# A preactivation attention block on one core: low products last at the image seams, weight waits by group, other orders at four seams

## The chip, the core and the metric

One core of one Trainium2 chip runs the whole program. The metric is the device time of one execution in microseconds (us); lower is better. The engines are named as in the profile: PE (TensorE; PEld is its weight load), DVE (VectorE), ACT (ScalarE), POOL (GpSimd) and SP (SyncE, which issues the transfers here).

## The reference

Two images of 512 channels and 64 x 64 pixels (N = 4096) are group-normalized in 32 groups and go through an attention block with 256 inner channels, which is added back to the input. Everything is fp32.

```
xf    = _gn(x).reshape(b, c, n)
g_vec = mean(softmax(xf, axis=2) * xf, axis=2)
kv_in = concat([broadcast(g_vec), xf], axis=1)
q = _proj(_proj(xf, q_w1, q_g1, q_b1), q_w2, q_g2, q_b2)
k = _proj(_proj(kv_in, k_w1, k_g1, k_b1), k_w2, k_g2, k_b2)
v = _proj(kv_in, v_w, v_g, v_b)
attn = softmax(einsum('bcn,bcm->bnm', q, k) * 256 ** -0.5)
ctx  = einsum('bnm,bcm->bcn', attn, v)
out  = x + _proj(ctx, o_w, o_g, o_b)
```

`_proj` is a 1x1 convolution (a matrix product over channels), a gain and a bias for each output channel, and a ReLU. The half of each key and value weight that meets g_vec is the same for every pixel, so it enters as a bias.

## The kernel before

**Products.** Each fp32 operand of a large product is split into a high part (a cast to fp32r) and a low part (value minus high part), and a product is three: high times high, high times low, low times high. `linear` (matmuls at line 849, in `three`) writes them for one group of 128 output channels: per group of 128 input channels the three in turn, all into one PSUM bank. A group of q1, k1 or the first image's blocks is therefore 12 matmuls of 512 columns, one of q2, k2, a score block or the output projection 6. ACT makes the high parts of weights and of the first channel group of x, POOL the high parts of the other three groups; DVE makes the low parts.

**Stages of an image.** The 4096 pixels are 8 blocks of 512 (`NBLK`), or 32 attention tiles of 128 queries (`TPB` = 4 per block).

- *Statistics.* The first image is loaded by SP block by block (one transfer of 1 MB for each block, all 8 in a row, then four small constants, the query weights and the key and value weights). DVE takes statistics per block (line 1423), then means, variances and `rstd` follow with two small PE products. The second image's statistics are taken during the first image's attention.
- *Queries.* `q1` (first layer) and `q2` (second layer) over the 8 blocks. For each block ACT applies the ReLU into `lin` (L607), makes `h_hi` (L595), DVE makes `h_lo` (`q1_low`, L1095) and the next block's `x_lo` or `x_lo_odd` (`x_low_block`, L1073). In between ACT takes exponentials for the global vector and DVE multiplies and sums them (`global_sum`, L1157), two of 1024 elements per block. POOL multiplies the value weights by their gain during this stage (`gain_values_weights`, L290). The low parts of the key and value weights (`w_lo`) are made on DVE group by group in `input_weights_low` (L1164) in the last four blocks, and those of the second key layer in `keys_weights_low` (L1171).
- *Junction.* PE waits for all the low weights (`wkv_split`), then takes the first block's `k1`, the last block's `q2`, and two small products with the global vector `g_vec` (L1026, L1029) into PSUM banks 7 and 6. DVE turns these into `k_bias` and `v_bias` (L1388 to L1391), and only then ACT may apply the ReLU of the first key block, and DVE goes on with `kv_block`.
- *Keys and values.* Per block `values_k2`: four value tiles (`values`, 12 matmuls of 256 columns each) and the second key layer, then `k1` of the next block. x comes again from DRAM in halves (`x_blk`); DVE makes its low half in `x_low_half` (L1081).
- *Attention.* For each tile of 128 queries PE computes 8 score blocks; DVE copies them out with a row maximum (L1192) and turns the exponentials (L1217 is the negated maximum), ACT takes the exponentials in four chunks (`exponential`, L682), SP moves the turned chunks by DMA into `pt_raw` (L454), ACT casts each chunk to `pt_hi` (`pt_high`, L690), POOL makes `pt_lo` (L315), and PE takes the context in four chunks (L918 and L922). The pipeline runs one tile ahead: ACT's `step` takes the exponentials of tile t+1 around the chunk casts of tile t.
- *Output.* For each block of 512 queries, four groups of output channels: six matmuls (`project_out`), ReLU on ACT (L711), residual added by POOL (`add_residual`, L270) from `x_res`, store by SP (`store_out`), which also loads residuals 2 and 3 after the stores of 0 and 1. `x_res` and `y_out` have two places each; the last block has two more outputs in `y_last`.

**The seam between the images** is `last_step` of the first image on every engine. It overlaps the last tile and the last output projection with the second image's coefficients, the split of its query weights (ACT `q2_weights_high` L572, then `q1_weights_high` L577; DVE `q_weights_low` L1088) and its first block's `x_hi` and `x_lo`. PE takes `q1` of the second image's block 0 there, its first output group, then the last context tile's transposes (`turn_context`, L932), its second output group, and then the four output projections. At the head of the program the same `q1` stands directly behind the coefficients.

**What sets the order.** Nothing is scheduled by a tool: every engine has its own list, written out by hand, and engines meet at semaphores that are waited for by count. An instruction that waits holds up all that stand behind it on its engine.

## Time and profile before

| what | value |
|---|---|
| median of 3 runs | 1966.88 us (1965.58 to 1970.52) |
| profiled execution | 1970.8 us |
| its span | 1968.9 us, 31,014 instructions |
| mean granted TensorE clock | 0.996 |
| PE busy | 1894.3 us, 96% of the span |
| DVE, ACT, POOL busy | 1180.2 us (60%), 896.6 (46%), 915.1 (46%) |

The span runs from the first to the last instruction of the profiled execution; its own time lies 1.9 us above, and all places in the program below are given in microseconds from the span's start. The first image's queries begin at about 40, its keys at 118, its attention at about 260; the seam lies at 990 to 1015, and the second image's attention ends with the span.

### The profile page before, as it was taken

The numbers are of one execution on the slowest core, as the hardware profiler recorded it, in microseconds if no ns is written. First come the engines' busy times: TensorE is split into PE (matmuls) and PEld (weight loads), VectorE is DVE, ScalarE is ACT, GpSimd is POOL, SyncE is SP. The second block draws the span as 40 slices with busy tenths as digits, with TensorE's granted clock in tenths as the row PEclk, the third lists the DMA queues.
The fourth block names the chain that finished last, engine by engine and source line by source line (L and its number), as shares of the span: only waits on it lengthen the run. The fifth ranks groups of instructions, "written<-read, shape, count | busy, mean of one in ns | idle before, by whom it ended". The sixth has DMA issues, their size and how long they took to land.

```text
span 1968.9 us, 31014 instructions
## 1 busy us (share of the span) xinstructions
PE 1894.3 (96%) x9656; PEld 1607.6 (82%) x9656; DVE 1180.2 (60%) x2269; ACT 896.6 (46%) x1334; POOL 915.1 (46%) x528
## 2 busy tenths in 40 slices
PE   2989999999999999999979999999999999999998
PEld 1778888888888888888867888888888888888886
DVE  7976675565656565565669667555455555555552
ACT  1754344444344444444458444444434444444443
POOL 1535434444443444444465562454545344444344
PEclk9999999999999999999999999999999999999999
DMA  6122155555454545555762222554444444444443
GB/s 243 43 86 73 50 123 129 132 122 140 105 144 101 144 112 140 121 139 127 215 210 69 92 80 46 118 131 108 126 112 117 107 123 101 123 115 119 119 120 104
DMA packets 223147, 232.75 MB, mean 118 GB/s; under 512 B 21504, under 2 KB 189696, under 8 KB 223104
## 3 DMA queue, kind: packets, MB, share of 16 engines
q1 hardware_dynamic: 223104, 232.23, 44.8%
q8 instruction: 21, 0.34, 0.1%
q14 instruction: 22, 0.18, 0.0%
HBM read 72.76 MB, written 25.17 MB: 50 GB/s over the span
## 4 chain that ended last, share of the span: by engine, by line
PE 85%; DVE 7%; issue 3%; SPq 2%; DMA 2%; POOL 1%; ACT 1%; POOLq 0%; DVEq 0%; ACTq 0%
PE ps L849 51%; PE ps L918 22%; PE ps L922 11%; DVE e_img L1157 1%; SPq L454 1%; DVE x_lo L1073 1%; DVE x_lo_odd L1073 1%; DVE h_lo L1095 1%; DMA x_img<-in_x_dram 1%; PE ps L932 1%; DVE max_part L1328 1%; SPq L396 0%; POOL pt_lo L315 0%; DMA w_raw<-in_w_proj_dram 0%; DMA pt_raw<-probs 0%
## 5 line engine op out<-in xcount | busy, mean ns | idle before, releaser
L315 POOL TENSOR_TENSOR pt_lo<-pt_raw,pt_hi 128x1024 fp32r<-128x1024 f32 x256 | 619.6, 2436 | 781.4 <-ACT pt_hi L690 781.2
L1192 DVE TENSOR_SCALAR_CACHE_REDUCE probs<-ps 128x512 f32<-128x512 f32 x512 | 350.9, 690 | 510.9 <-PE ps L849 502.6
L918 PE MATMUL ps<-v_hl,pt_hi 128*128 128x512 f32 x2048 | 517.9, 395 | 2.0 <-ACT pt_hi L690 2.0
L918 PEld LDWEIGHTS ps<-v_hl,pt_hi 128*128 128x128 f32 x2048 | 368.6, 189 | 69.4 <-ACT pt_hi L690 2.4
L690 ACT CAST pt_hi<-pt_raw 128x1024 fp32r<-128x1024 f32 x256 | 267.3, 1044 | 326.9 <-DMA pt_raw<-probs 311.3
L849 PE MATMUL ps<-k_hi,q_hi 128*128 128x512 f32 x1024 | 399.5, 390 | 0.5 <-DVE probs L1192 0.5
L849 PE MATMUL ps<-k_lo,q_hi 128*128 128x512 f32 x1024 | 398.9, 390 | 0.0
L849 PE MATMUL ps<-k_hi,q_lo 128*128 128x512 f32 x1024 | 398.6, 389 | 0.0
L1205 DVE STREAM_TRANSPOSE probs<-probs 128x1024 f32<-128x1024 f32 x248 | 308.9, 1246 | 112.6 <-ACT probs L682 99.3
L682 ACT ACTIVATE probs<-probs,neg_max 128x1024 f32<-128x1024 f32 x256 | 292.3, 1144 | 41.7 <-DVE neg_max L1217 41.7
L922 PEld LDWEIGHTS ps<-v_hl,pt_lo 128*128 128x128 f32 x2048 | 279.0, 190 | 21.9 <-POOL pt_lo L315 2.1
L922 PE MATMUL ps<-v_hl,pt_lo 128*128 128x256 f32 x2048 | 285.9, 282 | 0.7 <-POOL pt_lo L315 0.7
L704 ACT CAST ct_hi<-ps 128x256 fp32r<-128x256 f32 x64 | 23.8, 372 | 443.5 <-PE ps L932 443.5
L849 PEld LDWEIGHTS ps<-k_hi,q_hi 128*128 128x128 f32 x1024 | 192.4, 188 | 40.6 <-DVE probs L1192 2.1
L849 PEld LDWEIGHTS ps<-k_hi,q_lo 128*128 128x128 f32 x1024 | 192.3, 188 | 40.4
L849 PEld LDWEIGHTS ps<-k_lo,q_hi 128*128 128x128 f32 x1024 | 192.4, 188 | 38.1
L299 POOL TENSOR_SCALAR x_blk<-x_blk,neg_mean,unit 128x256 f32<-128x256 f32 x112 | 78.5, 714 | 100.1 <-DMA x_blk<-in_x_dram 100.1
L270 POOL TENSOR_TENSOR y_out<-y_out,x_res 128x512 f32<-128x512 f32 x60 | 79.6, 1337 | 40.9 <-ACT y_out L711 40.7
L1243 DVE TENSOR_TENSOR q_lo<-q_raw,q_hi 128x256 fp32r<-128x256 f32 x64 | 71.7, 1123 | 7.1 <-ACT q_hi L676 7.1
L849 PE MATMUL ps<-w_hi,x_hi 128*128 128x256 f32 x256 | 72.7, 284 | 0.0
L849 PE MATMUL ps<-w_lo,x_hi 128*128 128x256 f32 x256 | 72.4, 283 | 0.0
L849 PE MATMUL ps<-w_hi,x_lo 128*128 128x256 f32 x256 | 72.4, 283 | 0.0
(145 smaller groups left out, 2176.3 us busy)
## 6 DMA issues: line engine op xcount, KB each, us to landing
pt_raw<-probs SPq DMA_DIRECT2D x1000, 128.0 KB, 2.7
x_res<-in_x_dram SPq DMA_DIRECT2D x96, 256.0 KB, 3.3
x_img<-in_x_dram SPq DMA_DIRECT2D x16, 1024.0 KB, 12.1
out_dram<-y_out SPq DMA_DIRECT2D x60, 256.0 KB, 2.7
x_blk<-in_x_dram SPq DMA_DIRECT2D x28, 512.0 KB, 3.8
q_scratch<-lin SPq DMA_DIRECT2D x32, 256.0 KB, 2.1
q_raw<-q_scratch SPq DMA_DIRECT2D x64, 128.0 KB, 2.5
pt_raw<-turned_first SPq DMA_DIRECT2D x24, 128.0 KB, 2.7
```

The source lines that it names most:

```text
L270: nc.gpsimd.tensor_tensor(row, row, x_res[:, co % 2], ALU.add)\
L299: last = nc.gpsimd.tensor_scalar(x_blk[:, c, cols], x_blk[:, c, cols], neg_mean[:, c:c + 1], unit[:], ALU.add, ALU.mult)
L315: nc.gpsimd.tensor_tensor(pt_lo[:, at].rearrange("p m (a j) -> p m a j", a=NQ), pt_raw[:, c].rearrange("p a m j -> p m a j"), pt_hi[:, at] ...
L682: nc.scalar.activation(probs[:, c + 1], probs[:, c + 1], ACT.Exp, bias=neg_max[:, parity:parity + 1], accum_out=row_sums[:, parity, c:c + ...
L690: nc.scalar.copy(pt_hi[:, place(c, last)].rearrange("p m (a j) -> p m a j", a=NQ), pt_raw[:, c].rearrange("p a m j -> p m a j")).then_inc( ...
L849: last = nc.tensor.matmul(out_ap, w, m, start=(k == 0), stop=(k == n - 1))
L918: nc.tensor.matmul(bank, pt_hi[:, at, k], v_hl[:, m], start=(m == 0), stop=False)
L922: last = nc.tensor.matmul(bank[:, 0:TC], pt_lo[:, at, k], v_hl[:, m, 0:TC], start=False, stop=(m == NT - 1))
L1073: last = nc.vector.scalar_tensor_tensor(out=lo[:, c], in0=x_img[:, c, key_cols(block)], scalar=neg_mean[:, c:c + 1], in1=hi[:, c].bitcast( ...
L1192: nc.vector.tensor_scalar(score_cols(j), ps[:, S_BANK + j % RING_S], SCALE, None, ALU.mult, ALU.max, accum_out=blk_max[:, j:j + 1]).then_i ...
L1205: nc.vector.transpose(probs[:, c].rearrange("p (r m j) -> p r m j", r=NQ, m=KT), probs[:, c + 1].rearrange("p (m r j) -> p r m j", r=NQ, m ...
L1243: nc.vector.tensor_tensor(q_lo[:, slot], q_raw[:, slot], q_hi[:, slot].bitcast(F32), ALU.subtract)\
```

## The change

Six edits, each of order or of waits; the products and sums are the same.

1. *Low products last in `q1` of block 0, of both images.* New functions `q1_first` and `q1_first_low` on PE: the 16 products with the high x come first for both output groups, waiting for each channel group's weights alone, and the 8 with the low x come behind. At the seam the transposes of the last context tile stand between the two. DVE makes `wq_lo` ahead of block 0's `x_lo`; at the seam it also takes the last context row ahead of `x_lo`, and ACT splits the second layer's weights behind the last context part. ACT finishes `q1` of block 0 (`finish_q1(b, 0)`) ahead of the output projections, not behind.
2. *Weights waited for by group.* `k1_first` waits for `w_lo` of each channel group as it comes to it. DVE makes the last group's right behind `x_lo`, two global sums earlier, and the second key layer's behind `g_wide`, while the products with the global vector run.
3. *First values in front of the global vector.* `values(b * NBLK, 0)` stands ahead of the two products with `g_vec`, and `values` 1 to 3 behind them; the global products move to PSUM banks 3 and 2, and PE waits for `glob_done` ahead of the second key layer.
4. *The first attention tile.* ACT casts the tile's last chunk (`pt_high(t, 3)`) ahead of all four exponentials of the next tile, not between the second and the third; only in the first tile of an image.
5. *The end.* In the last image's last block the residuals 2 and 3 are loaded early, into a part of `probs` that is then free (`x_end`), by the new `load_end` on SP, and DVE adds all four residuals in place of POOL. SP's stores there load nothing more.
6. *The head.* The first and the last block of the first image are loaded in four transfers of a channel group each (`load_quarters`), with a semaphore for each; DVE's statistics wait per quarter. The last block's quarters stand behind the constants in SP's list, and one constant, the gains and biases of the values, behind the query weights with a semaphore of its own.

Where PE's order changes, at the seam, before (the first output group's products with high and low x in turn, the transposes of the last context tile, the second group):

```order
L849 MATMUL ps<-x_hi,wq_lo 128x512
L849 MATMUL ps<-x_lo,wq_hi 128x512
L932 MATMUL ps<-ident,ctx_row 128x128 x2
L849 MATMUL ps<-x_hi,wq_hi 128x512
L849 MATMUL ps<-x_hi,wq_lo 128x512
L849 MATMUL ps<-x_lo,wq_hi 128x512
```

And now:

```order
L912 MATMUL ps<-x_hi,wq_hi 128x512
L913 MATMUL ps<-x_hi,wq_lo 128x512
L999 MATMUL ps<-ident,ctx_row 128x128 x2
L920 MATMUL ps<-x_lo,wq_hi 128x512 x8
L883 MATMUL ps<-ct_hi,wo_hi 128x512
L883 MATMUL ps<-ct_hi,wo_lo 128x512
```

The `x_lo` products of both groups (L920) have moved behind the transposes (L999), and stand directly ahead of the output projection.

DVE at the first image's junction, before, from block 7's `x_lo` to the last two global sums:

```order
L1073 SCALAR_TENSOR_TENSOR x_lo<-x_img,neg_mean,x_hi 128x512 x4
L1157 SCALAR_TENSOR_TENSOR e_img,ex_part<-e_img,x_img 128x1024 x2
L1164 SCALAR_TENSOR_TENSOR w_lo<-w_raw,rstd,w_hi 128x256 x2
L1171 TENSOR_TENSOR w_lo<-w_raw,w_hi 128x512
L1342 TENSOR_REDUCE x_max<-max_part 128x4
L1343 TENSOR_TENSOR pair_max<-pair_max,x_max 128x16
L1346 TENSOR_TENSOR pair_max<-pair_max,rstd 128x16
L1095 TENSOR_TENSOR h_lo<-lin,h_hi 128x512 x2
L1157 SCALAR_TENSOR_TENSOR e_img,ex_part<-e_img,x_img 128x1024 x2
```

Now, from the same `x_lo` to the last two global sums:

```order
L1145 SCALAR_TENSOR_TENSOR x_lo<-x_img,neg_mean,x_hi 128x512 x4
L1236 SCALAR_TENSOR_TENSOR w_lo<-w_raw,rstd,w_hi 128x256 x2
L1229 SCALAR_TENSOR_TENSOR e_img,ex_part<-e_img,x_img 128x1024 x2
L1167 TENSOR_TENSOR h_lo<-lin,h_hi 128x512 x2
L1427 TENSOR_REDUCE x_max<-max_part 128x4
L1428 TENSOR_TENSOR pair_max<-pair_max,x_max 128x16
L1431 TENSOR_TENSOR pair_max<-pair_max,rstd 128x16
L1229 SCALAR_TENSOR_TENSOR e_img,ex_part<-e_img,x_img 128x1024 x2
```

The last group's `w_lo` (128x256 x2) is two sums earlier, the small maxima stand behind `h_lo`, and the second layer's `w_lo` (128x512) is gone from here. Further down on DVE, from the last steps to the global vector through `g_wide` to the bias of the keys, now:

```order
L1465 TENSOR_TENSOR small<-small,mean_g 128x4
L1466 SCALAR_TENSOR_TENSOR g_vec<-small,rstd 128x4
L1469 TENSOR_SCALAR g_wide<-group_mean,g_vec 128x128 x4
L1243 TENSOR_TENSOR w_lo<-w_raw,w_hi 128x512
L1474 TENSOR_TENSOR k_bias<-ps,aff 128x2
```

The second layer's `w_lo` stands between `g_wide` and `k_bias`, which waits for PE's products with the global vector.

ACT at the first attention tile, before, from the first two chunk casts of tile 0 (L690) through the exponentials of tile 1 (L682) to its context part:

```order
L690 CAST pt_hi<-pt_raw 128x1024 x2
L676 CAST q_hi<-q_raw 128x256
L690 CAST pt_hi<-pt_raw 128x1024
L682 ACTIVATE probs,row_sums<-probs,neg_max 128x1024 x2
L690 CAST pt_hi<-pt_raw 128x1024
L682 ACTIVATE probs,row_sums<-probs,neg_max 128x1024 x2
L690 CAST pt_hi<-pt_raw 128x1024
L697 ACTIVATE ctx_part<-ps,row_inv 128x256
```

And now (casts L715, exponentials L707):

```order
L715 CAST pt_hi<-pt_raw 128x1024 x2
L701 CAST q_hi<-q_raw 128x256
L715 CAST pt_hi<-pt_raw 128x1024 x2
L707 ACTIVATE probs,row_sums<-probs,neg_max 128x1024 x4
L715 CAST pt_hi<-pt_raw 128x1024
L722 ACTIVATE ctx_part<-ps,row_inv 128x256
```

The cast of the tile's last chunk has moved from between the second and the third exponential to ahead of the first.

The diff, cut; new semaphores, the bodies of the loading functions on SP and the wait per quarter in the statistics are left out, as described above.

```diff
@@ -350,8 +362,8 @@
...
                     q_weights_low(b + 1)
-                for co in range(NC):
-                    add_residual(b * NBLK + NBLK - 1, co, True)
+                    for co in range(NC):
+                        add_residual(b * NBLK + NBLK - 1, co, True)
@@ -514,8 +533,12 @@
...
                     arrived(b + 1, range(2, 4))
+                else:
+                    sp.wait_ge(turned, START + (b + 1) * (NT * NCH))
+                    load_end(b, blk, 2)
+                    load_end(b, blk, 3)
                 for co in range(NC):
-                    store_out(b, blk, co, True)
+                    store_out(b, blk, co, True, not more_images)
                     if more_images and co == 1:
@@ -546,13 +569,15 @@
...
-            for n in range(NBLK):
+            load_quarters(0)
+            for n in range(1, NBLK - 1):
                 load_block(0, n)
             sp.dma_start(aff[:], affine).then_inc(const_in, 16)
-            sp.dma_start(vaff[:], v_affine).then_inc(const_in, 16)
             sp.dma_start(ident[:], ident_in).then_inc(const_in, 16)
             sp.dma_start(group_mean[:], group_in).then_inc(const_in, 16)
+            load_quarters(NBLK - 1)
             load_weights(slice(0, NWQ), wq_in)
+            sp.dma_start(vaff[:], v_affine).then_inc(vaff_in, 16)
             load_weights(slice(NWQ, NW), wkv_in)
@@ -718,9 +743,12 @@
...
                     ct_high(t - 1, g * NC, i - 1)
+                if first:
+                    pt_high(t, 3)
                 exponential(t + 1, (i + 1) % 2, 0)
                 exponential(t + 1, (i + 1) % 2, 1)
-                pt_high(t, 3)
+                if not first:
+                    pt_high(t, 3)
                 exponential(t + 1, (i + 1) % 2, 2)
@@ -768,14 +796,18 @@
...
                     deviation(b + 1)
-                    q2_weights_high(b + 1)
+                    act.wait_ge(wq_in, b * 16 + 32)
+                    act.wait_ge(pv_done, START + (b + 1) * (NT * NCH) - (NCH - SPLIT_CHUNKS))
                     q1_weights_high(b + 1)
                 ctx_part_out(t, 1)
+                if more_images:
+                    q2_weights_high(b + 1)
                 ct_high(t, g * NC, TPB - 1)
...
                     x_high_block(b + 1, 1, 1, x_hi_odd)
+                    finish_q1(b + 1, 0)
                 for co in range(NC):
@@ -798,8 +831,8 @@
...
                 global_exp(b, NPAIR - 1, 2)
+                global_exp(b, NPAIR - 1, 3)
                 finish_q2(b, NBLK - 2)
-                global_exp(b, NPAIR - 1, 3)
                 pair_scales(b)
@@ -835,6 +868,7 @@
...
             x_high_block(0, 1, 1, x_hi_odd)
+            finish_q1(0, 0)
             with act.Fori(0, BATCH - 1) as b:
@@ -857,33 +891,66 @@
...
+            def q1_first(b):
+                for oc in range(NO):
+                    pe.wait_ge(q1_out, START + results(b, 0, oc) + 1 - NO)
+                    cols = slice(oc * P, (oc + 1) * P)
+                    for c in range(NC):
+                        if oc == 0 and c == 0:
+                            pe.wait_ge(xh_ready, q_half(b, 0, 0) + 2)
+                        elif oc == 0:
+                            pe.wait_ge(xh_half, b * Q_STEPS * (NC - 1) + c)
+                        if oc == 0:
+                            pe.wait_ge(wq_split, b * NC + c + 1)
+                        nc.tensor.matmul(ps[:, oc], wq_hi[:, WQ1 + c, cols], x_hi[:, c], start=(c == 0), stop=False)
+                        nc.tensor.matmul(ps[:, oc], wq_lo[:, WQ1 + c, cols], x_hi[:, c], start=False, stop=False)
+            def q1_first_low(b):
+                pe.wait_ge(xl_ready, START + q_half(b, 0, 1) + 1)
+                for oc in range(NO):
+                    cols = slice(oc * P, (oc + 1) * P)
+                    for c in range(NC):
+                        last = nc.tensor.matmul(ps[:, oc], wq_hi[:, WQ1 + c, cols], x_lo[:, c], start=False,
+                                                stop=(c == NC - 1))
+                    last.then_inc(q1_ready, 1)
...
+            def k1_first(b):
+                pe.wait_ge(xl_ready, START + kv_half(b, 0, 1) + 1)
+                for oc in range(NO):
+                    pe.wait_ge(q1_out, START + results(b, NBLK - 1, oc) + 1)
+                    cols = slice(oc * P, (oc + 1) * P)
+                    for c in range(NC):
+                        pe.wait_ge(wkv_split, b * (NC + 1) + c + 1)
+                        nc.tensor.matmul(ps[:, oc], w_hi[:, WK1 + c, cols], x_hi[:, c], start=(c == 0), stop=False)
+                        nc.tensor.matmul(ps[:, oc], w_lo[:, WK1 + c, cols], x_hi[:, c], start=False, stop=False)
+                        last = nc.tensor.matmul(ps[:, oc], w_hi[:, WK1 + c, cols], x_lo[:, c], start=False,
+                                                stop=(c == NC - 1))
+                    last.then_inc(k1_ready, 1)
...
@@ -983,11 +1050,10 @@
...
                 if more_images:
-                    pe.wait_ge(wq_split, (b + 2) * NC)
-                    q1(b + 1, 0, x_hi, x_lo, range(0, 1))
+                    q1_first(b + 1)
                 turn_context(t, g * NC, TPB - 1)
                 if more_images:
-                    q1(b + 1, 0, x_hi, x_lo, range(1, NO))
+                    q1_first_low(b + 1)
@@ -1015,24 +1081,30 @@
...
-                pe.wait_ge(wkv_split, (b + 1) * (NC + 1))
-                k1(b, 0, True)
+                k1_first(b)
                 q2(b, NBLK - 1)
+                values(b * NBLK, 0)
                 pe.wait_ge(g_ready, b + 1)
+                pe.wait_ge(q2_out, START + results(b, NBLK, 0))
...
-                with pe.Fori(0, NBLK - 1) as blk:
+                for u in range(1, TPB):
+                    values(b * NBLK, u)
+                pe.wait_ge(glob_done, b + 1)
+                values_k2(b, 0, TPB)
+                k1(b, 1)
+                with pe.Fori(1, NBLK - 1) as blk:
                     values_k2(b, blk)
-                    k1(b, blk + 1, False)
+                    k1(b, blk + 1)
                 values_k2(b, NBLK - 1)
@@ -1274,12 +1346,25 @@
...
                     q_weights_low(b + 1)
+                finish_context(t, 1)
+                if more_images:
                     x_low_block(b + 1, 0, 0, x_hi, x_lo)
-                finish_context(t, 1)
                 ct_low(t, TPB - 1)
...
                     x_low_block(b + 1, 1, 1, x_hi_odd, x_lo_odd)
+                else:
+                    for co in range(NC):
+                        add_residual((b + 1) * NBLK - 1, co)
+            def add_residual(g, co):
+                row = out_row(co, True)
+                dve.wait_ge(o_relu, START + g * NC + co + 1)
+                if co < 2:
+                    dve.wait_ge(x_res_in[co], g * (16 * NC // 2) + 16)
+                else:
+                    dve.wait_ge(x_end_in[co - 2], 16)
+                nc.vector.tensor_tensor(row, row, x_res[:, co] if co < 2 else x_end(co), ALU.add).then_inc(y_ready, 1)
@@ -1358,14 +1443,14 @@
...
                         exp_bias(b, n // 2, more_images)
+                    if n == NBLK - 1:
+                        input_weights_low(b, NC - 1)
                     global_sum(b, pair, c)
                     global_sum(b, pair, c + 1)
-                    if n >= NBLK - NC:
+                    if NBLK - NC <= n < NBLK - 1:
                         input_weights_low(b, n - NBLK + NC)
-                    if n == NBLK - 1:
-                        keys_weights_low(b)
-                        pair_exponents(b)
                 q1_low(b, NBLK - 1)
+                pair_exponents(b)
                 global_sum(b, NPAIR - 1, 2)
@@ -1384,9 +1469,10 @@
...
                 last.then_inc(g_ready, 1)
+                keys_weights_low(b)
                 dve.wait_ge(glob_ready, b + 1)
@@ -1418,19 +1504,22 @@
...
             coefficients(0)
+            q_weights_low(0)
             x_low_block(0, 0, 0, x_hi, x_lo)
-            q_weights_low(0)
             x_low_block(0, 1, 1, x_hi_odd, x_lo_odd)
```

## Rows read from the trace of the kernel before

**Rows 1.** Waits of PE: instruction <- releaser: us in total, times, longest us
```profile
PE ps L849 <- DVE wq_lo L1088: 8.6, 1, 8.6
PE ps L849 <- issue: 6.9, 1, 6.9
PE ps L849 <- DVE w_lo L1171: 5.5, 2, 3.3
...
PE ps L918 <- ACT pt_hi L690: 2.0, 2, 1.0
...
PE ps L849 <- ACT lin L607: 1.6, 1, 1.6
```

**Rows 2.** Windows: us, busy us (x) of PE, PEld, DVE, ACT, POOL, PEclk, DMA, GB/s
```profile
40.45:45.57 5.12, 5.12 (x13) 4.01 (x12) 5.12 (x6) 0.12 (x1) 0.00 (x0) 1.00 0.00 0
50.50:113.10 62.60, 57.84 (x243) 44.34 (x242) 62.39 (x84) 49.90 (x82) 28.92 (x20) 1.00 0.14 51
104.37:108.92 4.55, 4.55 (x21) 3.75 (x20) 4.48 (x9) 2.33 (x5) 0.54 (x1) 1.00 0.00 0
118.14:121.12 2.98, 2.98 (x8) 2.32 (x7) 2.94 (x7) 0.84 (x3) 0.00 (x0) 0.50 0.86 241
```

**Rows 3.** Timeline, 0 to 75: start us, us, instruction, [idle before <- releaser]
```profile
25.35 2.47 DVE L1423 BATCH_NORM_STATS2 bn_part<-x_img 128x6 f32<-128x512 f32 x4 [0.24 <-DMA x_img<-in_x_dram]
...
33.63 1.71 ACT L577 ACTIVATE wq_hi<-w_raw,rstd 128x256 fp32r<-128x256 f32 x4 [1.91 <-DVE rstd L1324]
33.63 4.59 DVE L1073 SCALAR_TENSOR_TENSOR x_lo<-x_img,neg_mean,x_hi 128x512 fp32r<-128x512 f32 x4
...
50.49 1.65 DVE L1095 TENSOR_TENSOR h_lo<-lin,h_hi 128x512 fp32r<-128x512 f32 x2 [3.25 <-ACT h_hi L595]
```

**Rows 4.** Timelines of POOL and DVE around 57 us
```profile
56.91 3.48 POOL L290 TENSOR_TENSOR w_raw<-w_raw,vaff 128x1024 f32<-128x1024 f32 x1
...
56.91 1.21 DVE L1157 SCALAR_TENSOR_TENSOR e_img<-e_img,x_img 128x1024 f32<-128x1024 f32 x1
...
58.06 3.42 DVE L1157 SCALAR_TENSOR_TENSOR e_img<-e_img,x_img 128x1024 f32<-128x1024 f32 x1
```

**Rows 5.** Timeline, 126 to 146, the global vector
```profile
126.83 1.84 PE L1026 MATMUL ps<-g_vec,wg_raw 128*128 128x1 f32 x16
...
138.80 1.22 DVE L1081 TENSOR_TENSOR x_lo<-x_blk,x_hi 128x1024 fp32r<-128x1024 f32 x1
```

**Rows 6.** Chain of waits, 0 to 200: start us, us, instructions
```profile
130.50 2.89 PE ps L849 x24
```

**Rows 7.** Timelines of SP's queue and ACT, first attention tile
```profile
263.45 2.02 SPq L454 DMA_DIRECT2D pt_raw<-probs  x2
...
266.87 1.15 ACT L682 ACTIVATE probs<-probs,neg_max 128x1024 f32<-128x1024 f32 x1 [1.49 <-DVE neg_max L1217]
```

**Rows 8.** The page, parts 5 (busy, mean ns) and 6 (KB, us to landing)
```profile
L690 ACT CAST pt_hi<-pt_raw 128x1024 fp32r<-128x1024 f32 x256 | 267.3, 1044 | 326.9 <-DMA pt_raw<-probs 311.3
...
pt_raw<-probs SPq DMA_DIRECT2D x1000, 128.0 KB, 2.7
x_res<-in_x_dram SPq DMA_DIRECT2D x96, 256.0 KB, 3.3
```

**Rows 9.** Timeline, 990 to 1012, the seam
```profile
993.56 0.62 ACT L572 CAST wq_hi<-w_raw 128x512 fp32r<-128x512 f32 x1 [3.04 <-DMA w_raw<-in_w_proj_dram]
...
994.70 2.16 DVE L1088 SCALAR_TENSOR_TENSOR wq_lo<-w_raw,rstd,wq_hi 128x256 fp32r<-128x256 f32 x4 [1.90 <-ACT wq_hi L577]
...
996.77 4.08 DVE L1073 SCALAR_TENSOR_TENSOR x_lo<-x_img,neg_mean,x_hi 128x512 fp32r<-128x512 f32 x4
...
1010.32 0.78 ACT L711 ACTIVATE y_out<-ps,aff 128x512 f32<-128x512 f32 x1 [3.12 <-PE ps L849]
```

**Rows 10.** Timeline, 1940 to 1970, the end
```profile
1961.54 0.78 ACT L711 ACTIVATE y_last<-ps,aff 128x512 f32<-128x512 f32 x1 [0.58 <-PE ps L849]
1963.71 2.60 POOL L270 TENSOR_TENSOR y_last<-y_last,x_res 128x512 f32<-128x512 f32 x2 [2.75 <-DMA x_res<-in_x_dram]
```

66 lines of the change are left out of this document (40 added, 26 removed).

## The prediction

> **What bounds the kernel now.** I read the list of waits of TensorE (PE) first, since the page puts PE at 96% of the span: there is little left but its gaps. The reader is to see that few gaps remain and that they stand at the ends of stages: 8.6 us before the first projection, 6.9 at the seam between the images, 5.5 in two waits before the keys' first product (3.3 and so 2.2), 2.0 in two waits in the first attention tile of each image, and 1.6 behind a ReLU after the seam [rows 1]. Next the busy times by stretch: PE issues a 512-column matmul every 0.427 us at the start (12 steps in 5.12) and every 0.2275 later (20 in 4.55). One stretch, at 118 us, has a granted clock of 0.50, the 1.2 GHz level, and it came after the 3.3 us wait; the rows at the start are as slow as those, though the clock's column reads 1.00 there. The same view shows who sets the pace of the first image's projections, from 50.5 to 113.1: VectorE (DVE) is busy 62.39 of 62.60 us, PE is not [rows 2]. Then the timelines around each gap.
>
> **The head, 3.8 us.** (1) Loading by quarters. The last block's statistics begin at 25.35 after only 0.24 idle and take 2.47 [rows 3]: VectorE needs 2.47 of each 2.71 us that a block takes to land, so it cannot run ahead. With the last block in quarters behind the constants, VectorE ends block 6 at 25.1 and the four quarters at 27.6, not 27.8: 0.2 gained. The four more waits and the six more load issues per pair of blocks hide while earlier loads still land; if they did not, the price is rival 3. (2) Order. Before, VectorE makes the four parts of x_lo from 33.63 to 38.2, then wq_lo, and PE waits for both. After, wq_lo comes first; its first part needs one of ScalarE's four casts, 1.71/4 = 0.43 [rows 3], and one VectorE pass over the same 256 columns, which I put at the same, so PE starts near 34.5. Its 16 products of the high x take 16 x 0.427 = 6.8 to 41.3, the 8 low ones 1.8 to 3.4 more: done at 43 to 45, well ahead of the 50.49 at which ScalarE's h_hi of them ends now. But PE doesn't set the pace there. VectorE does, and what it gains is its own idle time: 3.25 us before 50.49, waiting for ScalarE's h_hi behind PE [rows 3]. Its work up to there is unchanged and has 0.43 more waiting in it: 3.25 - 0.43 + 0.2 = 3.0. (3) A meeting with GpSimd (POOL). One sum over 1024 elements took 3.42 at 58.06, against 1.21 for the one just before it, while POOL multiplied the value weights for 3.48 from 56.91 [rows 4]. POOL follows PE there, PE leads by some 2.5 us more, and the multiplication then lies beside another VectorE instruction. It gains 0 to 2.2; I take 0.8, nearer to no gain, since POOL's other passes still fall on passes of x_lo (4.59 for four at 33.63, where wq_lo and POOL's casts now meet) [rows 3].
>
> The Trainium skill (SBUF — State Buffer, Who interferes with whom) says that a VectorE instruction with two inputs in SBUF is blocked for the whole of a GpSimd one that reads SBUF, and one with a single input isn't. By that rule the multiplication would come to lie beside the block maximum, which has one input, and the whole 2.2 would be gained, 1.4 more than in my sum.
>
> **The junction of projections and keys, 4.2 us.** Before, the first key product waits for w_lo of all four channel groups and of the second layer. After, each group is waited for alone, the fourth group's w_lo stands directly behind x_lo, and the second layer's stands behind the global vector, where VectorE idles. PE is free 3.3 us before the end of that wait and needs the fourth group only after nine matmuls (2.0 us), so the wait goes: 3.3 in the first image, 2.2 in the second. With it goes the half clock: some 8 matmuls at 0.427, not 0.2275, 1.6 us, in the first image alone. What is late next is the global vector. From its first matmul at 126.83 a chain through the biases, the ReLU and VectorE's splits leads to x_lo's second half, which ends at 140.02 [rows 5], and PE waits for that. The values of the first tile, 12 matmuls (two such groups take 2.89 [rows 6]), now stand ahead of it and delay this chain by 1.45 in each image. The later values are left to cover less: this only moves idle time. First image 3.3 + 1.6 - 1.45 = 3.45, second 2.2 - 1.45 = 0.75. Bounds: 2.0 if the clock falls all the same and PE waits a little, 7.1 if the values cost nothing.
>
> **The first attention tile, 2.7 us lost.** ScalarE now casts chunk 3 of tile 0 before it takes the exponentials of tile 1. That chunk's last DMA is issued at about 264.9 (the row of two issues ends at 265.47 [rows 7]) and lands 2.7 later by the page's median of its kind [rows 8], so near 267.6. The exponentials began at 266.87 [rows 7]. ScalarE now stands before the chunk, casts it in 1.04 (the page's mean of this cast [rows 8]) and starts them at 268.65, 1.8 later. Behind them are the transposes, SP's issues of tile 1 and the copies of tile 2's scores, which need tile 1's chunks moved off; PE's fifth score block needs the first copy. PE first gains its wait for the cast, 1.0 in each image [rows 1], and then stands in the scores until that chain arrives. I take the full 1.8 for the first image and half, 0.9, for the second, whose landing these rows don't show. Bounds: a gain of 2.0 (the waits go and the chain has slack) and a loss of 3.6.
>
> **The seam between the images, 6.0 us.** ScalarE splits the first layer's weights at 993.56, when their load has landed, without the 0.62 cast ahead of it; VectorE's wq_lo, 2.16 from 994.70, ends near 996.3. Then one context row, estimated at 0.5 from a piece of wq_lo, and x_lo starts where it did, at 996.8, and ends at 1000.85 [rows 9]. PE, which stood 6.9 us [rows 1], has its 16 high products done by 998.5 at full clock, 1001.6 at half. Only the 8 low ones follow: 1.8 us, so 1002.7, and the output projection's first ReLU, one group of six matmuls and 0.2 later, falls at 1004.3, not 1010.32 [rows 9]: 6.0. The 1.6 us wait after it [rows 1] goes too, since ScalarE finishes block 0 ahead of the projections, but I don't count it: POOL must add four residuals, two of them after reloads, before it makes the next x_hi, and that chain hangs on the first ReLU. Bounds: 4.0 (a slower x_lo) and 7.6.
>
> **The end, 3.2 us.** The last ReLU ends at 1962.32. Before, POOL waited 2.75 for residuals whose loads follow a store, and ended its two adds (2.60) at 1966.31 [rows 10]. After, these residuals lie ready, and VectorE adds in some 0.8 (half of the 1.65 for two such passes [rows 3]): 1963.1. The store and its landing are as before: 3.2; with POOL's 1.3 per add, 2.7.
>
> **The sum.** 3.8 + 4.2 - 2.7 + 6.0 + 3.2 = 14.5 us. The profiled execution took 1970.8, so 1956.3 against it; it is 3.9 above the median of the three runs, 1966.88, against which I forecast 1952.4.
>
> **The rivals.** Rival 1: the first tile's new order pays. The landing near 267.6 speaks against it; for it, that the queue's issue just before took longer than its neighbours. Then +2.0 instead of -2.7: 19.2 gained, 1947.7. Rival 2: VectorE keeps all. PE's early start is swallowed in a stage where VectorE has 0.2 us to spare, two-input passes collide anew with POOL, and the junction is bound by the chain behind the global vector. For it stand the 62.39 of 62.60; against it, that the 3.25 is VectorE's own idle. Without head and junction 6.5 remains: 1960.4. Rival 3, the other side: the quarters don't overlap. A 256 KB load takes 3.3 us from issue to landing [rows 8]; eight one after another take 26.4, where two blocks took 5.4, and everything starts 21.0 later: 6.5 slower, 1973.4. It decides from a gap of about 2.4 us between landings of quarters. Against it: at present blocks land back to back with several in flight.
>
> The Trainium skill (DMA: Bandwidth & Descriptors, Bandwidth) advises batching loads to 1 MiB or more for 75% of the peak, and so speaks against the quarters. Rival 3 is this rule taken at its worst.
>
> **How the numbers follow.** Forecast 0.63, rival 1 0.12, rival 2 0.17, rival 3 0.04, and 0.04 that parts of the change cancel to nothing. The range 1945 to 1961 takes in the terms' bounds, rivals 1 and 2, and leaves out rival 3 and the tails. About 0.3%, 5.9 us, is what a measurement of this kernel can tell from no change. Rival 2 lies just above that and gives a third of its chance to no change: faster 0.86, same 0.09, slower 0.05.
>
> **What would show it.** Right: PE's first 512-column matmul near 34.5; VectorE's h_lo near 47.5; no 3.3 us wait and no half clock before the keys; at the seam a PE gap under 1 us, then one of about 2 before the low products; the last add about 1 us after the last ReLU; and a new PE wait on VectorE's score copies in tile 2. Wrong: VectorE idle as before in the first stage, a granted clock of 0.50 in a new place, or quarters that land more than 1 us apart.

## The result, and the profile after

The changed kernel takes **1962.52 us** (median of 20 runs, 1956.84 to 1966.90) against 1967.70 of the kernel before (20 runs, 1964.90 to 1970.52): a ratio of **0.9974, 95% interval 0.9967 to 0.9980**. It is 5 us faster, not 15, and lies above the end of the range. The profiled execution took 1964.56 us with a span of 1962.6, 6.3 less than the span of the profiled execution before.

The waits of PE in the changed kernel (instruction, releaser, us in total, times, longest), from the list that [rows 1] are taken from:

```profile
PE ps L883 <- DVE probs L1264: 4.6, 2, 2.4
PE ps L912 <- DVE wq_lo L1160: 4.6, 2, 3.6
...
PE ps L1069 <- DVE small L1396: 3.5, 2, 2.6
...
PE ps L883 <- DVE x_lo L1145: 3.1, 2, 2.6
```

The 8.6, the 6.9 and the 5.5 of [rows 1] are gone: PE's first wait for `wq_lo` is 3.6 now. New are 4.6 on the copies of the scores, in two waits, 3.1 on `x_lo`, mostly in one of 2.6, and a longest wait of 2.6 for `small`, the variances of the second image's groups. So waits went and waits came. Where, a table of PE's lead tells: both programs issue 9656 matmuls, and the n-th of them stands at the same place of the work wherever no order was changed around it. From the two traces:

| place (n-th matmul of PE) | before | after | lead | gained on the way | predicted |
|---|---|---|---|---|---|
| second layer of block 0 (88) | 62.82 | 61.44 | 1.4 | 1.4 | 3.8, the head |
| second key block done (430) | 146.44 | 141.68 | 4.8 | 3.4 | 3.45 |
| after the second attention tile (1400) | 324.00 | 321.39 | 2.6 | -2.2 | -1.8 |
| last tile of the image (4730) | 980.47 | 977.86 | 2.6 | 0 | 0 |
| second image, second layer of block 2 (5000) | 1051.30 | 1045.43 | 5.9 | 3.3 | 6.0, the seam |
| second image, keys (5260) | 1106.25 | 1100.68 | 5.6 | -0.3 | 0.75 |
| after its second attention tile (6250) | 1289.57 | 1284.94 | 4.6 | -0.9 | -0.9 |
| last matmul (9655) | 1961.11 | 1958.10 | 3.0 | -1.6 | 0 |
| end of the span | 1968.90 | 1962.64 | 6.3 | 3.2 | 3.2 |

Half of the terms are there, within 0.4 us: the first junction, both first tiles, the end. The head, the seam and the second junction are short by 2.4, 2.7 and 1.1, and 1.6 goes in a place that no term named.

**The head.** VectorE's timeline of the changed kernel (start us, duration, instruction, idle time before and its releaser):

```profile
8.34 0.69 DVE L1512 BATCH_NORM_STATS2 bn_part<-x_img 128x6 f32<-128x512 f32 x1 [2.33 <-DMA x_img<-in_x_dram]
11.06 2.47 DVE L1512 BATCH_NORM_STATS2 bn_part<-x_img 128x6 f32<-128x512 f32 x4 [2.02 <-DMA x_img<-in_x_dram]
...
35.94 3.44 DVE L1160 SCALAR_TENSOR_TENSOR wq_lo<-w_raw,rstd,wq_hi 128x256 fp32r<-128x256 f32 x4 [0.66 <-ACT wq_hi L602]
...
49.50 1.28 DVE L1167 TENSOR_TENSOR h_lo<-lin,h_hi 128x512 fp32r<-128x512 f32 x2
...
55.55 3.40 DVE L1229 SCALAR_TENSOR_TENSOR e_img<-e_img,x_img 128x1024 f32<-128x1024 f32 x1
```

The first three quarters of block 0 are read by 6.0, the last only at 8.34, after 2.33 idle, and block 1 at 11.06, after 2.02 more; before, that was at 9.08. All later blocks keep this delay. At 35.94 `wq_lo` takes 3.44 for its four passes, and h_lo starts at 49.50 where it was 50.49 [rows 3]: VectorE's idle 3.25 is gone, and its whole work lies later. The meeting with POOL has not gone, it has changed places: the first of the two sums is now the long one, 3.40, and POOL multiplies beside it (POOL's timeline):

```profile
55.48 2.38 POOL L302 TENSOR_TENSOR w_raw<-w_raw,vaff 128x1024 f32<-128x1024 f32 x1
```

**The first attention tile.** Timelines of ScalarE and VectorE:

```profile
261.92 1.05 ACT L715 CAST pt_hi<-pt_raw 128x1024 fp32r<-128x1024 f32 x1 [1.31 <-DMA pt_raw<-probs]
262.87 1.15 ACT L707 ACTIVATE probs<-probs,neg_max 128x1024 f32<-128x1024 f32 x1
...
274.27 0.69 DVE L1264 TENSOR_SCALAR_CACHE_REDUCE probs<-ps 128x512 f32<-128x512 f32 x1 [4.59 <-DMA pt_raw<-probs]
```

ScalarE casts the last chunk as soon as it lands and starts the exponentials at 262.87, a lead of 4.0 over 266.87 [rows 7]; PE had a lead of 4.8 ahead of this tile (n = 1100: 263.29 and 258.46). The next copy of scores stands until 274.27, after 4.59 idle, for the chunks to be moved off. PE waits for it.

**The clock.** Five windows of the changed kernel behind its new waits (columns as in [rows 2]):

```profile
275.50:278.50 3.00, 3.00 (x9) 2.33 (x8) 1.84 (x6) 2.18 (x3) 3.00 (x2) 0.50 0.87 200
989.70:992.00 2.30, 2.30 (x7) 1.78 (x6) 1.36 (x6) 0.79 (x3) 1.22 (x2) 0.50 1.04 387
1019.70:1022.50 2.80, 2.80 (x8) 2.23 (x7) 2.80 (x6) 2.21 (x4) 2.80 (x2) 0.50 0.18 70
1234.70:1237.50 2.80, 2.80 (x8) 2.12 (x8) 2.17 (x4) 1.57 (x3) 2.80 (x2) 0.50 0.67 168
1951.70:1954.00 2.30, 2.30 (x7) 1.81 (x6) 0.00 (x0) 0.00 (x0) 0.00 (x0) 0.50 0.00 0
```

All five have a granted clock of 0.50, the level of 1.2 GHz. Ahead of them PE had waited 2.41 us (on the score copies, at 275.0), 2.60 (on the variances, at 988.7), 2.64 (on `x_lo`, at 1019.2), 2.19 (on the score copies, at 1233.6), and, at the last one, 1.08 and 0.92 one close after the other. (The expectations below count the same waits 0.16 longer.) The waits of 1.0 and 0.4 in the first tile before had no such stretch behind them: in this execution several short waits were turned into one long one, and PE paid for it a second time. Of the five stretches only the one at 1019 stands in a second profile of this kernel, further down.

**The seam.** The product of the group variances waits for two VectorE passes over 128x4 elements:

```profile
984.12 2.24 DVE L1395 TENSOR_TENSOR small<-small 128x4 f32<-128x4 f32 x1
986.40 2.26 DVE L1396 TENSOR_TENSOR small<-small,mean_var 128x4 f32<-128x4 f32 x1
```

POOL subtracts beside them, four passes with no gap:

```profile
979.26 9.38 POOL L327 TENSOR_TENSOR pt_lo<-pt_raw,pt_hi 128x1024 fp32r<-128x1024 f32 x4 [5.14 <-ACT pt_hi L715]
```

PE's last context products stand behind this wait, and so does VectorE's last context row (VectorE, a little later):

```profile
991.86 1.68 DVE L1160 SCALAR_TENSOR_TENSOR wq_lo<-w_raw,rstd,wq_hi 128x256 fp32r<-128x256 f32 x4 [0.72 <-ACT wq_hi L602]
...
996.86 0.48 DVE L1303 SCALAR_TENSOR_TENSOR ctx_row<-ps,row_inv,ctx_part 128x256 f32<-128x256 f32 x1 [3.32 <-ACT ctx_part L722]
...
997.26 3.52 DVE L1145 SCALAR_TENSOR_TENSOR x_lo<-x_img,neg_mean,x_hi 128x512 fp32r<-128x512 f32 x4
```

`wq_lo` is done at 993.54, and `x_lo` starts only behind the row, after 3.32 idle.

**Behind the seam** (ScalarE's first ReLU of the output projection, POOL, VectorE):

```profile
1004.35 0.78 ACT L736 ACTIVATE y_out<-ps,aff 128x512 f32<-128x512 f32 x1 [0.58 <-PE ps L883]
...
1012.85 1.71 POOL L281 TENSOR_TENSOR y_last<-y_last,x_res 128x512 f32<-128x512 f32 x1 [0.65 <-DMA x_res<-in_x_dram]
...
1014.56 3.21 POOL L320 TENSOR_SCALAR x_hi<-x_img,neg_mean,unit 128x512 fp32r<-128x512 f32 x3
...
1017.87 1.18 DVE L1145 SCALAR_TENSOR_TENSOR x_lo<-x_img,neg_mean,x_hi 128x512 fp32r<-128x512 f32 x1 [0.58 <-POOL x_hi L320]
```

The first ReLU starts at 1004.35, 6.0 ahead of the 1010.32 of [rows 9], as forecast in absolute time, though 2.6 of it PE had brought along. But POOL's last residual add, on a reload, ends at 1014.56, and only then does POOL make the next block's high part, VectorE its low part, to 1019.05, and PE has waited 2.6 us for it.

**The end.** The last ReLU and VectorE's last add:

```profile
1958.53 0.78 ACT L736 ACTIVATE y_last<-ps,aff 128x512 f32<-128x512 f32 x1 [0.58 <-PE ps L883]
...
1959.34 0.69 DVE L1367 TENSOR_TENSOR y_last<-y_last,probs 128x512 f32<-128x512 f32 x1 [0.67 <-ACT y_last L736]
```

The add ends 0.7 us behind the ReLU, as the prediction had it (0.8), where POOL's ended 4.0 behind [rows 10].

### The profile page after: what moved, and what is told of

Same layout as the page of the kernel before. It is cut to its first block, busy times and chain, and to the rows that moved or that the text cites. A ratio compares the mean times of both kernels' runs of the same rounds, so it can differ in the third digit from the quotient of the medians.

```text
span 1962.6 us, 31009 instructions
## 1 busy us (share of the span) xinstructions
PE 1897.3 (97%) x9656; PEld 1610.5 (82%) x9656; DVE 1184.6 (60%) x2273; ACT 896.6 (46%) x1334; POOL 907.4 (46%) x524
## 4 chain that ended last, share of the span: by engine, by line
PE 88%; DVE 5%; DMA 2%; SPq 2%; issue 1%; POOL 1%; ACT 1%; DVEq 0%; ACTq 0%
PE ps L883 52%; PE ps L985 23%; PE ps L989 12%; SPq L470 1%; DVE x_lo L1145 1%; DVE max_part L1413 1%; DMA x_img<-in_x_dram 1%; DMA pt_raw<-probs 1%; PE ps L999 1%; DVE x_lo_odd L1145 1%; DVE e_img L1229 1%; POOL pt_lo L327 0%; DVE h_lo L1167 0%; DMA w_raw<-in_w_proj_dram 0%; SPq L408 0%
## 5 line engine op out<-in xcount | busy, mean ns | idle before, releaser
L715 ACT CAST pt_hi<-pt_raw 128x1024 fp32r<-128x1024 f32 x256 | 267.2, 1044 | 331.4 <-DMA pt_raw<-probs 315.5
L707 ACT ACTIVATE probs<-probs,neg_max 128x1024 f32<-128x1024 f32 x256 | 292.2, 1143 | 38.6 <-DVE neg_max L1289 38.6
## 6 DMA issues: line engine op xcount, KB each, us to landing
x_img<-in_x_dram SPq DMA_DIRECT2D x14, 1024.0 KB, 12.5
```

The costliest lines, as they stand in the source:

```text
L707: nc.scalar.activation(probs[:, c + 1], probs[:, c + 1], ACT.Exp, bias=neg_max[:, parity:parity + 1], accum_out=row_sums[:, parity, c:c + ...
L715: nc.scalar.copy(pt_hi[:, place(c, last)].rearrange("p m (a j) -> p m a j", a=NQ), pt_raw[:, c].rearrange("p a m j -> p m a j")).then_inc( ...
```

## The experiments

Every kernel below is the changed kernel with the edit shown, if nothing else is said. Ratios are to the kernel before, with 95% intervals; times are medians.

### The head: which quarters cost

```diff
-            load_quarters(0)
-            for n in range(1, NBLK - 1):
+            for n in range(NBLK):
                 load_block(0, n)
...
-            load_quarters(NBLK - 1)
```

No block is in quarters then, and the gains of the values stand among the constants again.

> The changed kernel with the head's loads as before: eight whole blocks, then the constants. Theory (the quarters cost): in the changed kernel's trace a part of block 0's last quarter lands at 8.3 us and block 1 at 11.0, where the kernel before had blocks 0 and 1 at 6.35 and 9.06, and all later blocks keep the 2 us; three constants ahead of the last block add 0.5. So the first group-mean matmul moves from 30.9 back to 29.2, and VectorE, which stands idle nowhere between 36 and 62, hands the 1.7 us on: first product near 34.9, second-layer product of block 0 near 59.8 instead of 61.4, total 1.7 us less than the changed kernel's 1962.5. Rival (the head is bound elsewhere, by POOL's passes beside VectorE's): the group means come at 29.2, but the second-layer product stays within 0.6 us of 61.4.

Measured: 1963.65 us (12 runs), 0.9973 (0.9963 to 0.9983). VectorE's timeline:

```profile
6.25 2.47 DVE L1510 BATCH_NORM_STATS2 bn_part<-x_img 128x6 f32<-128x512 f32 x4 [6.25 <-DMA x_img<-in_x_dram]
8.96 2.48 DVE L1510 BATCH_NORM_STATS2 bn_part<-x_img 128x6 f32<-128x512 f32 x4 [0.24 <-DMA x_img<-in_x_dram]
...
34.15 3.44 DVE L1158 SCALAR_TENSOR_TENSOR wq_lo<-w_raw,rstd,wq_hi 128x256 fp32r<-128x256 f32 x4 [0.66 <-ACT wq_hi L600]
...
47.72 1.28 DVE L1165 TENSOR_TENSOR h_lo<-lin,h_hi 128x512 fp32r<-128x512 f32 x2
```

The first two blocks are read at 6.25 and 8.96, 2.71 apart, `wq_lo` starts 1.8 earlier than in the changed kernel and h_lo too; the second-layer product of block 0 starts at 59.34 (61.44): 2.1 us, so the quarters cost 2 us at the head, and the rival that POOL sets the pace there falls. The time did not fall with it. In this profile the lead over the changed kernel shrinks to 1.0 at the last tile and is gone by the second image's keys, where a stretch at a clock of 0.50 stands that the changed kernel's profile doesn't have. That the total would fall by 1.7 was wrong or lies in the interval of 2 us each way; this run doesn't tell.

With the last block alone in quarters:

```diff
-QUARTERED = (0, NBLK - 1)
+QUARTERED = (NBLK - 1,)
...
-            load_quarters(0)
-            for n in range(1, NBLK - 1):
+            for n in range(0, NBLK - 1):
```

> The changed kernel with only the last block in quarters (the first whole again; constants and value gains placed as in the change). If the first block's quarters cost the 2 us: blocks land at 6.2, 8.9, 11.7 and on, the last quarter near 25.9 (block 6 at 22.5, the constants, 2.7), and the group means come at 29.0 or a little earlier. If the last block's quarters and the constants ahead of them cost it: the group means come at 30.5 or later. Total as the run with the plain loads, within its scatter.

Measured: 1959.70 us in one run. VectorE's timeline:

```profile
22.73 4.84 DVE L1511 BATCH_NORM_STATS2 bn_part<-x_img 128x6 f32<-128x512 f32 x8 [0.31 <-DMA x_img<-in_x_dram]
```

The last eight passes (block 6 and the four quarters) end at 27.57, as the prediction's 27.6. So it is the first block's quarters alone that cost. Why a part of the first block's last quarter lands 2 us late stays open.

### The first attention tile

```diff
-                if first:
-                    pt_high(t, 3)
                 exponential(t + 1, (i + 1) % 2, 0)
                 exponential(t + 1, (i + 1) % 2, 1)
-                if not first:
-                    pt_high(t, 3)
+                pt_high(t, 3)
```

> The changed kernel with ScalarE's first attention tile as before (the cast of the tile's last chunk between the second and third exponential). Theory (the new order costs): PE's wait on the score copies in the second tile (2.57 us at 275.0 and 2.35 at 1233.6) and the stretch at a granted clock of 0.50 behind it go, and the waits of the kernel before come back (1.2 and 0.5 per image, at full clock): 2.2 to 2.5 us per image in the first image, 1.2 to 2.5 in the second, 3.5 to 5 us less than 1962.5 in all. Rival (the wait stems from the score copies' own chain, SP's moves of the second tile, which issue slowly in either order): the wait stays at 2 us or more and nothing is gained.

Measured: 1961.06 us (6 runs), 0.9962 (0.9950 to 0.9974). The wait on the score copies is no longer in PE's list; that on the chunk's cast is back (PE's list):

```profile
PE ps L982 <- ACT pt_hi L715: 2.6, 3, 1.0
```

PE loses 0.3 us of lead over the first image's tile, not 2.2, and gains 1.6 over the second's, where it lost 0.9 (n = 5260 to 6250). No 0.50 stands there. That is 1.9 and 2.5 us, about the theory's numbers; in the time 1.5 us are left, inside the interval.

### The values ahead of the global vector

```diff
                 q2(b, NBLK - 1)
-                values(b * NBLK, 0)
...
-                for u in range(1, TPB):
+                for u in range(TPB):
                     values(b * NBLK, u)
```

> The changed kernel with the first values tile back behind the products with the global vector, in both images. Prediction's theory: the tile delays the chain to the key bias by 1.45 us in each image, so without it PE's first second-layer key product comes 1.45 earlier in each, 2.9 us less in all. Rival: the global vector itself is not ready before 121.9 us (PE's products with it waited 0.2 us in the first image and 1.06 in the second even behind the values), so PE would only idle there, and the time changes by less than 0.5 us in the first image and gets 0 to 1 us longer in the second.

Measured: 1963.81 us (11 runs), 0.9977 (0.9966 to 0.9988). PE's list has a new wait:

```profile
PE ps L1092 <- DVE g_wide L1468: 1.4, 1, 1.4
```

PE stands idle for `g_wide` in place of computing the values; over the first junction it gains 2.2, not 3.4. A stretch at 0.50 stands near 124 there; the changed kernel's second profile has the same stretch, and gains 2.3. So without the values nothing is gained: they cost nothing ahead of the global vector, which is late anyway. The prediction's theory falls, its rival stands.

### The variances at the seam

One line moved on PE:

```diff
-                    if more_images and c == 1:
+                    if more_images and c == 2:
                         group_variances(b + 1)
```

> The changed kernel with one line moved on PE: the group variances' product stands behind the third chunk of the last context tile instead of the second. Theory (PE waits at the seam for two tiny VectorE passes with two inputs, 2.24 and 2.26 us beside POOL's low parts, and clocks down behind it): the wait of 2.76 at 988.7 goes or falls under 0.5, no 0.50 stretch follows, and the first high products of the second image start without a new wait, since their weights were ready 2.7 us before: 2.7 + 1.4 = about 4 us less than 1962.5. Rival (the lateness is only passed on: rstd and the weights come later too, or the last residual chain behind the first ReLU, which bound PE 2.8 us at 1019.2, takes it back): the wait goes, but 2 us or more of it stand again before the high products or before the second image's third block.

Measured: 1960.89 us (6 runs), 0.9964 (0.9952 to 0.9977). Over the last tile's context PE's lead falls by 1.1, not 4.9; from the last tile to the third block it gains 6.2, not 3.3. The wait of 2.6 behind the seam stays. So 2.9 of the theory's 4 stand at the third block; the time fell by 1.6, inside the interval.

Then the two passes themselves:

```diff
-                stat(b, 4, nc.vector.tensor_tensor(small[:, 4], small[:, 4], small[:, 4], ALU.mult))
-                nc.vector.tensor_tensor(small[:, 3], small[:, 4], mean_var[:, :, 1], ALU.add).then_inc(stat_var, 1)
+                for c in range(NC):
+                    last = nc.vector.tensor_scalar(small[:, 3, c:c + 1], small[:, 4, c:c + 1], small[:, 4, c:c + 1],
+                                                   mean_var[:, c, 1:2], ALU.mult, ALU.add)
+                stat(b, 4, last)
+                dve.sem_inc(stat_var, 1)
```

> The changed kernel with the two two-input passes of the channel variances (square, add: 2.24 and 2.26 us at 984 to 989) replaced by four passes of one column each, d times d plus variance, with one tensor and two per-partition scalars as inputs. Theory (POOL's two-input subtraction holds VectorE's second tensor input): the four take 0.2 us each or less although POOL subtracts at the same time, the wait of PE for the variances (2.76 at 988.7) falls under 0.5 us, and no clock of 0.50 follows: about 4 us less in the profile's seam, as with the product moved back. Rival (POOL holds any VectorE instruction that reads SBUF, or the scalars count as an input): the first or the second of the four takes about 2 us, and the wait falls by less than 2.3 us.

Measured: **1959.02 us** (5 runs, 1958.05 to 1960.35), 0.9950 (0.9937 to 0.9963). VectorE and POOL at the seam:

```profile
979.96 1.95 DVE L1387 COPY small<-mean_var 128x4 f32<-128x4 f32 x1
...
984.36 0.82 DVE L1396 TENSOR_SCALAR small<-small,mean_var 128x1 f32<-128x1 f32 x4
```

```profile
979.49 9.45 POOL L327 TENSOR_TENSOR pt_lo<-pt_raw,pt_hi 128x1024 fp32r<-128x1024 f32 x4 [4.55 <-ACT pt_hi L715]
```

The four passes take 0.82 together, inside POOL's third subtraction, where the two before had taken 4.5. The wait for the variances is gone and no 0.50 stands there; from the last tile to the third block PE gains 6.4. It is shown that the form of these two passes made PE's wait, and that VectorE is not held whenever it reads SBUF beside POOL. That the second tensor input alone does it is not shown: the edit also made the passes one column wide. The Trainium skill (SBUF — State Buffer, Who interferes with whom) says that a VectorE instruction with two SBUF inputs is blocked by a GpSimd instruction that reads SBUF, whichever issues first holding the shared ports for its whole length, and that copies and tensor_scalar can be, in the modes that use both ports. The trace agrees: the passes with two inputs took 2.24 and 2.26, and the copy of 128x4 here, with one input, took 1.95, to the end of POOL's first pass. The four one-column passes took 0.2 each.

### POOL's order behind the seam

```diff
                     for co in range(NC):
+                        if co == 2:
+                            pool.wait_ge(img_ready, b * NBLK + NBLK + 3)
+                            x_high_rest(b + 1, 2, 2, x_hi)
                         add_residual(b * NBLK + NBLK - 1, co, True)
```

and block 2 leaves the loop of `image`; in the first image its high part is made ahead of the loop.

> The changed kernel with POOL making the high part of the second image's third block behind the first two residual adds at the seam, not behind all four (the last two wait for reloads). Theory (after the seam PE waits 2.8 us at 1019.2 for this block, through POOL's adds and the reloads): the wait goes, with the 1.5 us of half clock behind it: 3 to 4.3 us less at that place. Rival: VectorE, with the low parts and sums of the stage, is there the bound, and the wait comes back within the next two blocks: less than 1.5 us gained by the keys of the second image.

Measured: 1961.32 us (6 runs), 0.9957 (0.9945 to 0.9969). POOL's timeline:

```profile
1009.26 2.28 POOL L320 TENSOR_SCALAR x_hi<-x_img,neg_mean,unit 128x512 fp32r<-128x512 f32 x3
...
1012.36 1.28 POOL L281 TENSOR_TENSOR y_last<-y_last,x_res 128x512 f32<-128x512 f32 x1 [0.81 <-DMA x_res<-in_x_dram]
```

The block's high part is made from 1009.26 on, ahead of the two late adds; PE's wait for it falls from 2.64 to 0.43, with no 0.50 behind it, and behind the seam (n = 4856 to 5000) PE gains 0.6 where it lost 1.9. Of these 2.5 the second junction took back 2, in this profile, beside a stretch at 0.50: what is left by the second image's keys, 0.6, is the rival's outcome, though VectorE is not shown as its cause.

### Is the wait at the seam the program's

The kernel before, unchanged, six more times:

> The kernel before, unchanged, for a second profile. If the places of its stalls are the program's and not one execution's: PE waits 6.9 us at the seam and 3.3 and 2.2 before the keys, 0.75 for the group variances, two small VectorE passes of 1.2 and 2.3 us there, and stretches at a granted clock of 0.50 near 118 and 998, none near 275, 1234 or 1951. Rival: the stretches at 0.50 and the wait for the variances move between executions, and then the clock's part of the comparison of the two first profiles is chance.

> The kernel before, for a third profile. In its first, PE waits 0.75 for the variances and 7.0 for the second image's first products; in its second 2.8 and nothing. Theory (the seam's long wait belongs to the first execution, in which one of the query weights' sixteen pieces landed 0.9 us behind the others and two VectorE passes met POOL's; the seam's usual cost is some 4.5 us less than the prediction took): the third looks like the second. Rival: the 7.0 is usual and the second was the exception.

> The kernel before, fifth profile: no wait over 1 us ahead of the second image's first products (theory: the 7.0 is one execution's), and a time of 1966 to 1967; where the long wait does stand there, a time of about 1970.

The fourth, sixth and seventh have the same expectation. Times of the seven profiled executions: 1970.80, 1966.22, 1966.38, 1966.89, 1968.44, 1971.86 and 1967.52. The wait of 6.9 stands in the first and the sixth, the two slowest, and in none of the other five. Of the second, PE's list has this line and no "issue" line at the seam; VectorE's timeline follows:

```profile
PE ps L1003 <- DVE small L1311: 3.5, 2, 2.6
```

```profile
985.62 2.25 DVE L1310 TENSOR_TENSOR small<-small 128x4 f32<-128x4 f32 x1
987.90 2.27 DVE L1311 TENSOR_TENSOR small<-small,mean_var 128x4 f32<-128x4 f32 x1
...
993.42 1.67 DVE L1088 SCALAR_TENSOR_TENSOR wq_lo<-w_raw,rstd,wq_hi 128x256 fp32r<-128x256 f32 x4 [0.78 <-ACT wq_hi L577]
995.01 2.74 DVE L1073 SCALAR_TENSOR_TENSOR x_lo<-x_img,neg_mean,x_hi 128x512 fp32r<-128x512 f32 x4
```

The sixth:

```profile
PE ps L849 <- issue: 6.9, 1, 6.9
```

```profile
986.13 2.25 DVE L1310 TENSOR_TENSOR small<-small 128x4 f32<-128x4 f32 x1
988.41 0.16 DVE L1311 TENSOR_TENSOR small<-small,mean_var 128x4 f32<-128x4 f32 x1
...
995.13 2.37 DVE L1088 SCALAR_TENSOR_TENSOR wq_lo<-w_raw,rstd,wq_hi 128x256 fp32r<-128x256 f32 x4 [1.86 <-ACT wq_hi L577]
997.42 4.08 DVE L1073 SCALAR_TENSOR_TENSOR x_lo<-x_img,neg_mean,x_hi 128x512 fp32r<-128x512 f32 x4
```

In the second both small passes are held, 2.25 and 2.27, PE stands 2.6 us for the variances, with a clock of 0.50 behind it, and then nothing more. In the sixth, as in the first, the second pass takes 0.16, PE is early, and then `wq_lo` takes 2.37 for 1.67 and `x_lo` 4.08 for 2.74: PE waits 6.9. The long form costs 4.6 us more: from the last tile to the third block of the next image, the first profile takes 70.83 us, the second 66.26. So theory and rival of the third profile are decided: the 6.9 belongs to some executions. Against this usual form the changed kernel, whose own seam takes 67.57, gains nothing at the seam.

What parts the two forms stands in POOL's timeline, here of the second profile and then of the sixth:

```profile
980.75 9.40 POOL L315 TENSOR_TENSOR pt_lo<-pt_raw,pt_hi 128x1024 fp32r<-128x1024 f32 x4 [4.59 <-ACT pt_hi L690]
...
998.05 2.27 POOL L308 TENSOR_SCALAR x_hi_odd<-x_img,neg_mean,unit 128x512 fp32r<-128x512 f32 x3 [5.63 <-issue]
```

```profile
988.57 2.40 POOL L315 TENSOR_TENSOR pt_lo<-pt_raw,pt_hi 128x1024 fp32r<-128x1024 f32 x1 [0.21 <-ACT pt_hi L690]
...
994.90 3.07 POOL L308 TENSOR_SCALAR x_hi_odd<-x_img,neg_mean,unit 128x512 fp32r<-128x512 f32 x3 [1.64 <-issue]
```

In all five usual profiles POOL's four subtractions follow one another without a gap (9.38 to 9.41 us). In the two long ones the fourth waits 0.40 and 0.21 us for ScalarE's cast, and the second small pass runs in that gap. PE then has the variances at least 2 us sooner (7.5 and 8.1 us behind the last tile, for 10.2 to 11.6) and ends the context sooner. POOL waits for that end before it makes the next block's high part, which it now starts at 994.26 and 994.90, where the usual profiles have 998.05 to 999.36: beside `wq_lo` and `x_lo`. When the weights land does not part the forms: counted from the last tile (n = 4730), ScalarE's cast behind that landing starts 13.1 and 13.5 us later in the long form and 12.4 to 13.1 in the usual one. No run moved POOL's passes alone, so this chain is read from seven profiles and not shown by an edit.

The changed kernel again:

> The changed kernel, unchanged, for a second profile: the same waits as in its first, 30.9 for the means, 2.8 at the variances, 2.8 behind the seam, 2.4 to 3.3 in each image's second attention tile. Rival: some of them belong to one execution.

It took 1963.71 us. The waits are the same, within 0.7 each: 30.7, 2.6, 3.0, and 1.8 and 2.0 in the attention tiles, less than expected. The stretches at 0.50 behind the waits at 275, 988, 1234 and 1950 are not in it, the one at 1019 is, and one near 124 and one near 1080 are new. So the waits are the program's, and which of them is followed by 0.50 is in part the execution's.

### What the seam's edits are worth

The changed kernel with the seam's edits alone undone, and the version of the next section with the same undone. The main lines:

```diff
-                    q1_first(b + 1)
+                    pe.wait_ge(wq_split, (b + 2) * NC)
+                    q1(b + 1, 0, x_hi, x_lo, range(0, 1))
                 turn_context(t, g * NC, TPB - 1)
                 if more_images:
-                    q1_first_low(b + 1)
+                    q1(b + 1, 0, x_hi, x_lo, range(1, NO))
```

> The changed kernel with the seam's edits alone undone: PE's first output group and second of the next image's block 0 in one piece each around the transposes, low products in their old places; VectorE's low x ahead of the last context row; ScalarE's second-layer weights first and the block's ReLU behind the output projections. Theory (in the usual execution the old order has no long wait at the seam, so the edits give little there): its time is within 1.5 us of the changed kernel's 1962.5, and from the last tile to the second image's keys its profile stands within 2 us of the changed kernel's. Rival (the prediction's term holds): 6 us more, 1968.5, with a wait of 6 us or more ahead of the second image's first products.

Measured: 1963.67 us (12 runs), 0.9985 (0.9976 to 0.9993): 1.1 us more than the changed kernel by the medians, 2.2 by the ratios, whose intervals overlap. Not 6.

> The version with the four mended places, with the seam's edits undone as in the run without them. Theory (the edits' gain was covered by PE's wait for the variances ahead of them and by the third block's wait behind them, and shows once both are mended): 4 to 6 us more than the mended version's 1953.0, so 1957 to 1959, with a wait of 2 us or more ahead of the second image's first products or behind the seam. Rival (the seam's edits are worth nothing in either): 1952 to 1954.5.

Measured: 1957.74 us (5 runs), 0.9952 (0.9938 to 0.9966), 4.7 more than the mended version. PE's list:

```profile
PE ps L881 <- issue: 3.8, 1, 3.8
```

The wait ahead of the second image's first products is back, 3.8, with a clock of 0.50 behind it, and the one of 1.6 behind the ReLU. So about 5 of the 6 us of the edits were there, and were covered. It fits the two forms above: with the one-column variances PE is early in the old order as well, and POOL starts the next block's high part at 989.16, beside `x_lo` (3.09).

### The version with four places mended

The loads of the head as before, the first tile's order as before, the one-column variances (with the count moved onto the passes themselves) and POOL's order, together.

> The changed kernel with four edits together: loads of the head as before (2.0 us by the first profile of that edit), the first attention tile's order as before (1.9 in the first image, 2.4 in the second), the channel variances in four one-column passes (the wait of 2.8 us and the half clock behind it, 4.5), POOL's third block ahead of the last two residuals (2.0 to 2.5). If the profiles' stages add up: 2.0 + 4.3 + 4.0 + 2.2 = 12.5 us less than the changed kernel, about 1950. Rival (stages further on take back what earlier ones give, as in the run with plain loads alone, whose time did not fall): 1955 to 1959.

Measured: **1953.02 us** (5 runs, 1951.69 to 1955.72), **0.9924 (0.9911 to 0.9938)**: 9.5 less than the changed kernel, 15.4 less than the runs of the kernel before beside it (1968.44). PE's list no longer has a wait over 1.4 us behind the head (the last line is the head's own):

```profile
PE ps L883 <- DVE h_lo L1167: 4.1, 5, 1.1
...
PE ps L1069 <- DVE small L1396: 1.4, 1, 1.4
```

It falls 3 us short of the 12.5, and the edits of the loads, the tile and POOL alone gave less in time than their places gave in the profiles: 3.5 (variances), 1.5 (tile), 1.2 (POOL) and 1.1 lost (loads) make 5.1 by the medians, the four together 9.5.

## Why the prediction was wrong, step by step

- **The seam, 6.0: this is the step that failed by most.** It was built on a wait of 6.9 that two of seven profiled executions have. Against that form 3.3 were gained, against the usual one nothing: the lead of the changed kernel's two profiles over the five usual ones is 2.2 on average at n = 4730 and 2.2 at n = 5000. In the usual execution the same loss stands elsewhere, as the 2.6 for the variances and the half clock behind it, and the change doesn't touch that. Left out were this wait ahead of it (two passes of 0.16 that take 2.25 beside POOL; [rows 4] had shown a like case) and the one behind it. `x_lo` ended at 1000.78, for the 1000.85 of the forecast, and the first ReLU came at 1004.35, for 1004.3, but not by the forecast's chain: `x_lo` waited for the context row behind PE's wait for the variances, and not for `wq_lo`. That these places came out is luck. "It hangs on the first ReLU" was right of POOL's adds: the third and the fourth, which wait for reloads, start 6.3 and 8.1 us behind it before and 6.4 and 8.5 now. So POOL's next high part came 5.6 earlier (1014.56 for 1020.18) and PE 7.8 (n = 4856), and PE lost 1.9 of that again. The mended pair shows that the edits are worth 4.7 once both waits are gone.
- **What the sum was set against.** "14.5 against the profiled execution" was carried to the median as it stood. The prediction said itself that this execution was 3.9 above the median, and did not ask what made it so: it was the long form of the seam. But this is not all of the error. Against that same execution the changed kernel's profile gained 6.3, so 8.2 are missing in the terms themselves: 2.7 at the seam, 2.4 at the head, 1.1 at the second junction, 0.4 in the first tile and 1.6 in a place without a term.
- **The quarters, 0.2: the step that failed at the head.** Minus 2. The last block's came as forecast, to 27.6; the first block's were not looked at apart.
- **The head's order, 3.0:** without the quarters' cost the head gains 3.5 to 59.34. Right, within 0.5.
- **The meeting with POOL, 0.8:** nothing in the changed kernel. The price was right, the place wrong: POOL's multiplication met the first sum and not the block maximum ahead of it. By the rule of the Trainium skill (SBUF — State Buffer, Who interferes with whom) that the prediction named beside it the whole 2.2 would have been gained, had it met the maximum, which has one input; no run put it there.
- **The first junction, 3.45:** 3.4, in part by luck. The wait went, and in the first profile the half clock behind it. But the first values cost nothing, where 1.45 were set against them, and PE then waits 1.5 for h_lo, on POOL, and 0.8 for x_lo. In the second profile, with a stretch at 0.50 near 124, the gain is 2.3. The second image's 0.75 was -0.3.
- **The first tiles, -1.8 and -0.9:** -2.2 and -0.9. The exponentials were late by 0.8, not by 1.8, and some 1.5 us of the first are the clock, which no step counted.
- **The end, 3.2:** 3.2. Ahead of it, 1.6 were lost by a clock of 0.50 that the kernel before shows too in some executions (its second profile has one at 1949.8), and the changed kernel's second profile does not.
- **The rivals.** Rival 3, that quarters don't overlap, is refuted for the last block and holds in small for the first; the rule of the Trainium skill to batch loads to 1 MiB or more (DMA: Bandwidth & Descriptors, Bandwidth) spoke against both, and the trace agrees for the first block alone. Rival 2's mechanism, head and junction swallowed by VectorE, did not happen, though its time of 1960.4 came near. No rival was that the profiled execution itself was not the usual one.

The range of 1945 to 1961 had no term for that either. What stays open: why ScalarE's last cast comes late in some executions by the tenths that open the gap in POOL's row, how many of the timed runs have the long form, and why the last quarter of the first block lands late.

## What to carry to other kernels

When the profiled execution is slower than the median, find the wait that makes it so before anything is built on that wait, and look at a second profile; a term that rests on it counts against that execution only. At a seam where engines meet, follow the chain past the instruction that is moved, to the next two waits, because a gain is kept only where nothing else is due at the same time: here 6 us showed as 1 or 2 until a wait ahead and a wait behind were mended, and then as 5. Small passes with two inputs on VectorE belong where POOL is not at work, or in a form that it did not hold here: one column, with scalars for each partition. And a pass that is held can hide a later meeting: here PE, no longer held, reached the next block sooner, and POOL's work for it met VectorE's.

## What the hardware showed that was not expected

- A pass over 128x4 elements took 0.16 us in a gap of 0.21 between two POOL subtractions and 2.25 beside one of 2.4; four passes over 128x1 with per-partition scalars took 0.82 beside it.
- The same waits, in the same program, were followed by a granted clock of 0.50 in one execution and not in the other: PE's last two waits for VectorE in the kernel before, 1.1 and 0.9, have a stretch of 0.50 behind them in its second profile, from 1949.8 on, and none in its first. About 1.5 us go with each stretch, by PE's matmuls at 0.427 where they otherwise take 0.2275 [rows 2].
- Four transfers of 256 KB at the head of the queue made the first megabyte 2 us later than one transfer of 1 MB; the same four at the end of the loads made it no later.
